# Another bank for each PSUM use of a fused two-layer transformer kernel

## The diff under test

The order of the items stays as it was and is now written out as a table; behind each @ stand the first banks of the item's uses. `sm` and `tm` are the mask products of the causal layer, formerly done inside `s` and `t`; a causal pair's use is now listed at its mask item. The rings are gone.

```diff
-RING_BANKS = {"att": range(0, 4), "rest": range(4, 7)}
...
+TABLE = """
+t00000 s0022 tm00000@2 sm0022@0 pv1113 load01 stats2 y10@1
+t00001 s0023 tm00001@2 sm0023@4 h111 var2
+t00010 s0030 tm00010@0 sm0030@3 pv0000 xh2
+t00011 s0031 tm00011@2 sm0031@0 n111@6
+t00020 s0032 tm00020@4 sm0032@1 pv0001 y11@3
+t00021 s0033 tm00021@4 sm0033@0 o10@2 o11@0
+t00030 s0100 tm00030@5 sm0100@3 pv0002 m001@2 out
+t00031 s0101 tm00031@5 sm0101@0 turn2@24 bias1
+t00100 s0102 tm00100@5 sm0102@1 pv0003 qk00@3
+t00101 s0103 tm00101@5 sm0103@1 h000 qk01@4 qk10@3
+t00110 s0110 tm00110@0 sm0110@5 pv0010 qk11@2
+t00111 s0111 tm00111@4 sm0111@0 n000@3 v10@6 res
+t00120 s0112 tm00120@0 sm0112@4 pv0011 v11@6
+t00121 s0113 tm00121@1 sm0113@3 var3
+t00130 s0120 tm00130@0 sm0120@5 pv0012 m010@4 xh3
+t00131 s0121 tm00131@0 sm0121@2 turn3@16 x_load xr_load
+t01000 s0122 tm01000@2 sm0122@4 pv0013 load10 fills0@06
+t01001 s0123 tm01001@0 sm0123@3 h001 stats0
+t01010 s0130 tm01010@4 sm0130@2 pv0100 var0
+t01011 s0131 tm01011@0 sm0131@3 n001@2
+t01020 s0132 tm01020@3 sm0132@0 pv0101 fills1@63
+t01021 s0133 tm01021@1 sm0133@4 xh0
+t01030 tm01030@4 s1000@0 pv0102 m011@2 res_load
+t01031 tm01031@5 s1001@0 turn0@36 bias0
+t01100 tm01100@4 s1002@1 pv0103 c@3
+t01101 tm01101@0 s1003@3 h010 low_c
+t01110 tm01110@3 s1010@5 pv0110 fills2@01
+t01111 tm01111@4 s1011@2 n010@6 qc@3
+t01120 tm01120@1 s1012@4 pv0111 kc@6 qr@3
+t01121 tm01121@1 s1013@4 split00 qs@0
+t01130 tm01130@5 s1020@3 pv0112 m100@5 split01 kr@6
+t01131 tm01131@3 s1021@0 ks@2
+t10000@5 s1022@3 pv0113 load11 v00@2 v01@6
+t10001@0 s1023@3 h011 turned0 turned1
+t10010@5 s1030@2 pv1000 y00@3 split10
+t10011@4 s1031@3 n011@0 split11 y01@3
+t10020@4 s1032@1 pv1001 o00@6
+t10021@3 s1033@0 o01@2
+t10030@3 s1100@5 pv1002 m101@1 var1
+t10031@4 s1101@1 xh1
+t10100@0 s1102@2 pv1003 turn1@45 taps
+t10101@0 s1103@3 h100 logits@2 g0@5
+t10110@1 s1110@3 pv1010 router@6 u0@0
+t10111@5 s1111@2 n100@4 hid0
+t10120@0 s1112@5 pv1011 fills3@23
+t10121@0 s1113@4 route
+t10130@4 s1120@4 pv1012 m110@2 g1@3
+t10131@0 s1121@1 u1@6
+t11000@4 s1122@1 pv1013 load00 down0@54
+t11001@2 s1123@0 h101 hid1
+t11010@4 s1130@2 pv1100 fills4@65
+t11011@2 s1131@0 n101@4 g2@5 u2@4
+t11020@1 s1132@5 pv1101 down1@40
+t11021@4 s1133@1 hid2
+t11030@4 s0000 sm0000@0 pv1102 m111@2 fills5@01
+t11031@5 s0001 sm0001@2 g3@4
+t11100@2 s0002 sm0002@0 pv1103 u3@1
+t11101@4 s0003 sm0003@2 h110 down2@06 hid3
+t11110@2 s0010 sm0010@4 pv1110 fills6@12
+t11111@3 s0011 sm0011@5 n110@1 down3@26
+t11120@3 s0012 sm0012@1 pv1111 conv@53 relu0
+t11121@0 s0013 sm0013@1 relu1 relu2 relu3
+t11130@3 s0020 sm0020@5 pv1112 m000@1 fills7@60
+t11131@4 s0021 sm0021@1 simple
+"""
...
+def item_of(word):
+
+    name, _, banks = word.partition("@")
+    kind = name.rstrip("0123456789")
+    return (kind, *(int(d) for d in name[len(kind):])), tuple(int(d) for d in banks)
+
+
+PLACED = [item_of(word) for word in TABLE.split()]
+ORDER = [item for item, _ in PLACED]
...
 def width_of(use):
-    return 2 if ring_of(use) == "att" else 1
+    return 2 if kind_of(use) in ("s", "t") else 1
...
-PLACE = {}
-_next = {ring: 0 for ring in RING_BANKS}
-for _u in RING:
-    _r = ring_of(_u)
-    PLACE[_u] = RING_BANKS[_r][_next[_r]]
-    _next[_r] = (_next[_r] + width_of(_u)) % len(RING_BANKS[_r])
+PLACE = {u: k for i, banks in PLACED for u, k in zip(uses_of(i), banks, strict=True)}
```

More of the change, by code:

```diff
@@ L72 @@
 R_COLS = 1088
-RING_BANKS = {"att": range(0, 4), "rest": range(4, 7)}
 BEHIND = 3
 TURNS = B + BEHIND - 1
-STEPS = 2 * 2 * 2 * TT * 2
-LEAD = 10
 NORMS = (2, 3, 0, 1)
[L84 to L92, removed]
 def group_of(G):
     return G // 4, G // 2 % 2, G % 2
[L100 to L106, removed]
[3 rows of a table removed]
[L110 to L116, removed]
@@ L119, in order @@
[L119 to L143, removed]
@@ L146 @@
-ORDER = order()
+TABLE = """
[9 more added lines that the diff above has]
+t00101 s0103 tm00101@5 sm0103@1 h000 qk01@4 qk10@3
@@ L155, in uses_of @@
     kind, *i = item
-    if kind in ("t", "s", "m", "n", "y"):
+    if kind in ("sm", "tm") or kind in ("s", "t") and i[0]:
+        return [(i[0], kind[0], *i[1:])]
+    if kind in ("m", "n", "y"):
         return [(i[0], kind, *i[1:])]
@@ L187, in reader_of @@
     return "act" if kind in ("f", "c", "qc", "kc", "t", "m", "logits", "router") else "dve"
-def ring_of(use):
-    return "att" if kind_of(use) in ("s", "t") else "rest"
 def width_of(use):
-    return 2 if ring_of(use) == "att" else 1
+    return 2 if kind_of(use) in ("s", "t") else 1
 RING = [u for i in ORDER for u in uses_of(i)]
@@ L650, in _ @@
                     kind, *i = item
-                    if kind == "t":
+                    if kind == "tm" or kind == "t" and i[0]:
                         layer, hf, g, kt, jp = i
@@ L825, in _ @@
                     kind, *i = item
-                    if kind == "s":
+                    if kind == "sm" or kind == "s" and i[0]:
                         layer, hf, pr, qt = i
@@ L1046, in channels @@
                             [xt(cc) for cc in range(CC)]).then_inc(ring_filled, 1)
[L1048 to L1071, removed]
                 def from_comp(use, at):
@@ L1079, in _ @@
                     if kind == "s":
[L1080 to L1084, removed]
+                        layer, hf, pr, qt = i
+                        causal = layer == 0
+                        use = (layer, "s", hf, pr, qt)
+                        keys = (qt + 1) * P if causal else S
+                        if (pr, qt) == (0, 0):
+                            wait_for(pe, stacked[hf], b, 24 if hf == layer else 12)
+                        wait_free(pe, b, use)
+                        for side in range(2):
+                            r = slice(side * SIDE, side * SIDE + PARTS)
+                            last = nc.tensor.matmul(pair(use)[:, side, 0:keys], q_stack[r, hf, pr, qt * P:(qt + 1) * P],
+                                                    k_stack[r, hf, pr, 0:keys], start=True, stop=not causal)
+                        if not causal:
+                            last.then_inc(ring_filled, 1)
+                    elif kind == "sm":
+                        layer, hf, pr, qt = i
+                        for side in range(2):
+                            last = nc.tensor.matmul(pair((layer, "s", hf, pr, qt))[:, side, qt * P:(qt + 1) * P], identb[:, :],
+                                                    mask_q[:, :], start=False, stop=True)
+                        last.then_inc(ring_filled, 1)
                     elif kind == "t":
                         layer, hf, g, kt, jp = i
-                        causal = layer == 0
                         use = (layer, "t", hf, g, kt, jp)
-                        q0 = span(causal, kt)
+                        q0 = span(layer == 0, kt)
                         pr = 2 * g + jp
@@ L1096, in _ @@
                             last = nc.tensor.matmul(pair(use)[:, side, q0:S], k_stack[r, hf, pr, kt * P:(kt + 1) * P],
[L1097 to L1103, removed]
+                                                    q_stack[r, hf, pr, q0:S], start=True, stop=layer == 1)
+                        if layer:
+                            last.then_inc(ring_filled, 1)
+                    elif kind == "tm":
+                        layer, hf, g, kt, jp = i
+                        for side in range(2):
+                            last = nc.tensor.matmul(pair((layer, "t", hf, g, kt, jp))[:, side, kt * P:(kt + 1) * P],
+                                                    identb[:, :], mask_k[:, :], start=False, stop=True)
                         last.then_inc(ring_filled, 1)
```

## The program it belongs to

```python
x = x + _L0_attn_ref(_layernorm(x), ...)      # queries and keys through gelu and rope, causal
x = x + _L0_ffn_ref(_layernorm(x), ...)       # router, 4 experts, depthwise convolution
x = x + _L1_attn_ref(_layernorm(x), ...)      # not causal
x = x + _L1_ffn_ref(_layernorm(x), ...)       # gelu(x @ 2048 patterns), top-k, ...
...
scores = jnp.einsum('bhqd,bhkd->bhqk', q, k) * scale
attn = softmax(scores)
out = jnp.einsum('bhqk,bhkd->bhqd', attn, v)
```

## The kernel as it stood

| | |
|---|---|
| time, median of 3 (range) | 8523.84 us (8515.62 to 8525.07) |
| profiled execution: time, span | 8563.02 us, 8561.2 us |
| TensorE matmul busy | 6808.2 us (80%) |
| VectorE / ScalarE / GpSimd busy | 4917.3 (57%) / 4308.8 (50%) / 1116.7 us (13%) |
| granted TensorE clock, mean | 0.861 |
| idle before `t` products (L1096) | 992.5 us, of it 786.6 behind ScalarE's exponential |
| idle before `s` products (L1059) | 201.3 us, of it 192.2 behind VectorE's maximum |

### One profiled run, no edit

One profiled execution on the slowest core, in us unless ns is written; L12 is line 12 of the kernel. 1 busy time (PEld: TensorE's weight loads), 2 busy tenths in 40 slices (PEclk: granted clock), 3 DMA queues, 4 the chain that ended last, 5 costly groups with the idle time before them and its releaser, 6 DMA issues. The chain is left out here.

```text
span 8561.2 us, 117629 instructions
## 1 busy us (share of the span) xinstructions
PE 6808.2 (80%) x37009; PEld 3527.4 (41%) x37009; DVE 4917.3 (57%) x8724; ACT 4308.8 (50%) x6027; POOL 1116.7 (13%) x876
## 2 busy tenths in 40 slices
PE   6888888888888888888888888888888888888612
PEld 3444444444444444444444444444444444444300
DVE  5555555555555555555555555555555555555578
ACT  4555555555555555555555555555555555555300
POOL 2011111111110011111111110111111111101100
PEclk8888888888888888888888888889888888888755
DMA  3222222222222322222223322222222222232302
GB/s 96 59 63 52 57 61 51 48 61 57 63 59 60 63 54 55 61 58 52 52 55 63 63 56 63 53 56 61 57 49 56 55 63 63 56 63 57 102 30 98
DMA packets 288895, 513.65 MB, mean 60 GB/s; under 512 B 35856, under 2 KB 91664, under 8 KB 287632
## 3 DMA queue, kind: packets, MB, share of 16 engines
q1 hardware_dynamic: 288144, 504.43, 26.6%
HBM read 303.22 MB, written 196.61 MB: 58 GB/s over the span
## 5 line engine op out<-in xcount | busy, mean ns | idle before, releaser
L832 DVE TENSOR_REDUCE neg_max<-ring 128x2 f32<-128x1024 f32 (+3 forms) x2176 | 2221.8, 1021 | 2218.0 <-PE ring L1069 1316.2
L659 ACT ACTIVATE probs<-ring 128x1024 f32<-128x1024 f32 (+3 forms) x2176 | 1877.5, 863 | 1888.3 <-PE ring L1096 973.7
L1096 PE MATMUL ring<-q_stack,k_stack 50*128 50x512 f32 (+3 forms) x4352 | 1075.6, 491 | 992.5 <-ACT probs L659 786.6
L1013 PE MATMUL o_bank<-probs,values 128*32 128x512 f32 (+3 forms) x8712 | 1217.3, 637 | 2.9 <-PEq L1217 2.9
L1096 PEld LDWEIGHTS ring<-q_stack,k_stack 50*128 50x128 f32 x4352 | 438.5, 198 | 1834.5 <-ACT probs L659 1022.4
L1036 PE MATMUL ring<-xt,wf 128*128 128x512 f32 x2240 | 1115.7, 644 | 0.7 <-ACT xt L1260 0.7
L1059 PE MATMUL ring<-k_stack,q_stack 48*128 48x512 f32 (+3 forms) x4352 | 932.5, 424 | 201.3 <-DVE neg_max L832 192.2
L611 POOL TENSOR_TENSOR rstd<-var_eps,half_neg 128x4 f32<-128x4 f32 x136 | 138.1, 1016 | 4582.5 <-DVE var_eps L887 4582.5
L1036 PEld LDWEIGHTS ring<-xt,wf 128*128 128x128 f32 x2240 | 441.8, 208 | 638.9 <-issue 486.8
L691 ACT ACT_TABLE_LOAD x272 | 349.0, 1283 | 649.4 <-PE ring L1036 649.4
L997 PE MATMUL ring<-xt_hi,wh 128*128 128x512 f32 x1224 | 583.1, 476 | 40.1 <-ACT probs L659 40.1
(11 more groups left out here) (195 smaller groups left out, 9272.9 us busy)
## 6 DMA issues: line engine op xcount, KB each, us to landing
qk_dram<-qk SPq DMA_DIRECT2D x272, 512.0 KB, 2.8
q_stack<-qk_dram SPq DMA_DIRECT2D x816, 128.0 KB, 4.9
k_stack<-qk_dram SPq DMA_DIRECT2D x816, 128.0 KB, 7.1
out<-x_in SPq DMA_DIRECT2D x35, 512.0 KB, 2.9
res_dram<-xr SPq DMA_DIRECT2D x34, 512.0 KB, 3.4
x_in<-in_x SPq DMA_DIRECT2D x34, 512.0 KB, 3.4
xr<-in_x SPq DMA_DIRECT2D x34, 512.0 KB, 5.4
x_in<-res_dram SPq DMA_DIRECT2D x34, 512.0 KB, 3.2
```

The source lines that it names most:

```text
L659: nc.scalar.activation(probs[:, u % 2, 2 * jp:2 * jp + 2, q0:S], pair(use)[:, :, q0:S], ACT.Exp, scale=SCALE).then_inc(freed(use), 1)
L832: nc.vector.tensor_reduce(neg_max[:, hf, g, qt, :, at], pair(use)[:, :, 0:keys], AX.X, ALU.max, negate=True).then_inc(freed(use), 1)
L1013: last = nc.tensor.matmul(o_bank[32 * j:32 * j + 32, q0:S], values[:, layer, kt, h * VW:h * VW + 32], probs[:, u % 2, j, q0:S], start=kt = ...
L1096: last = nc.tensor.matmul(pair(use)[:, side, q0:S], k_stack[r, hf, pr, kt * P:(kt + 1) * P], q_stack[r, hf, pr, q0:S], start=True, stop=no ...
```

## Measured

The edit saved 3.1% of the run time.

The kernel takes 8254.11 us (median of 4 runs, 8250.79 to 8272.53) against 8519.73 us for the kernel before (median of 4, 8513.03 to 8525.07). The ratio is 0.9693, 95% interval 0.9676 to 0.971: about 266 us less.

What follows compares the result with a forecast made beforehand. TensorE was taken to set the loop's pace, busy or waiting for a bank. Some 530 us of waits counted, almost half taken off, left about 290 us of gain: 8230 us predicted, range 8010 to 8440.

Steps and rivals of the forecast that it cites:

- The main cause: In the loop, `t` pairs wait for an exponential before refilling their predecessor's banks: 394.8 us in 4000 us, 312 waits.
- 0.7 us of a wait of 1.27 us: Part of each `t` wait for an exponential counted as gained, the rest moving before the weighing: 218 us in 4000 us.
- the forecast's own example: At t00000, a 2.60 us gap, weighing 1.58 us later; `t` and `s`, about 0.8 us, can run inside the gap.
- 530 us: Gain over a loop of about 8000 us, from 218 + 48 = 266 us in 4000 us, before the deduction.
- almost half taken off: Deduction for entries following their own predecessor, single uses sharing banks, and waits for maxima's transfer and merged heads; leaves about 290 us.
- a small term of 48 us in 4000 us: Half of the 96.9 us that TensorE waited for row maxima (DVE waits, 108 of them) counted as gained.
- The forecast's row: Clock of 0.51 after the 2.60 us gap; fewer long gaps may raise the clock, counted only in the range.
- The rival: Score pairs and single uses queue behind slow readers, about 1 us at eight places in 34 turns: some 8790 us; slower 0.11.

## Review

### Why the prediction was right

Forecast were 8230 us, between 8010 and 8440, and a gain with a chance of 0.83; measured were 8254 us.

**The main cause held.** The forecast said that the kernel lost time because each transposed score pair (`t`) went into the banks of the `t` pair before it and so waited for its exponential, above all where ScalarE had just run two gelus. These waits fell from 786.6 to 117.9 us over the span. Putting only them back into the new table gave 8572.0 us, the old time (ratio 1.0033 to the kernel before). Six of the 64 `t` pairs of a turn, those behind a block of ScalarE work, carry about half of the gain or more: moving only them in the old kernel gained 146 us of 266 us (ratio 0.983; each move also frees the `t` pair behind it), and chaining only them in the new one left 0.8% of the 3.1%.

**Part of each wait only moved, as forecast.** Every second step ends in a weighing (probabilities times values) that needs the same exponential, so the forecast counted 0.7 us of a wait of 1.27 us. Counted from the `t` pair before, the six pairs start 6.4 us a turn sooner, and the weighings behind them 2.9 us sooner. In a kernel that freed two more of the new table's pairs, the wait of 1.32 us before `t` went, and the weighing came at the same time after the previous `t` pair: 3.42 against 3.43 us. At the forecast's own example, the start of a turn, the gap of 2.60 us before `t` became 0.78 us there and 0.80 us before the weighing. But the next product now shares a bank with the plain score pair before it, and from the last `t` pair of a turn to the third of the next hardly anything is gained: 9.36 us before, 9.31 us after.

**The size was near, in part by luck.** 530 us were counted and almost half taken off, for pairs that still follow their own predecessor, for single uses that share banks, and for the waits that stay; no row gave the half. The first is small: 117.9 us of `t` waits behind exponentials are left. `t` waits for the transfer of the row maxima stayed in the main (157.9 us before, 124.1 after). With the single uses' old three-bank waiting put back the kernel kept its gain (ratio 0.9625). The larger part was not in the forecast: `t` pairs now wait 265.1 us for row maxima and plain score pairs (`s`) 186.4 us for exponentials, since each kind lands in banks that the other has just used. These waits are crossed, from one kind to the other's reader. In all, TensorE's idle time before `t` fell by 342 us (992.5 to 650.5), before `s` it rose by 50 and before the weighing by 48 us.

**What the forecast missed: the `s` pairs can undo the gain.** They were entered as a small term of 48 us in 4000 us. With only their old waiting put back into the new table (each `s` pair behind the row maximum of the one before) the kernel took 8544.5 us, ratio 0.9998: all of the gain was gone. Not all of that is waiting. Of the 298 us by which this kernel's profiled span exceeds that of the change, 127 are idle time (`s` waits for maxima rose from 40.6 to 164.6 us) and 171 are busy time, at a clock of 0.855 against 0.871. So the loss is no measure of what the `s` pairs themselves gain. Nor must they be free for any gain at all: with every `s` pair left as it was in the old banks, moving six `t` pairs gained 146 us, while `s` waits for maxima rose from 192.2 to 348.3 us. What freeing the `s` pairs alone gives in the old banks was not tried.

**The clock belonged in the sum.** It was left to the range. TensorE's busy time fell by 60 us for the same matmuls (clock 0.861 to 0.871), about a fifth of the 312 us between the profiled spans; the remaining 252 us are idle time. The forecast's row, a clock of 0.51 behind the gap of 2.60 us, was one turn: the gap is the same in 33 turns, and in the step behind it the clock was 0.50 to 0.58 in 16 of them and 1.00 in 15.

**The rival came true in part.** It was that pairs and single uses would queue behind each other's slow readers, about 1 us at eight places in each of 34 turns, or 272 us, which would make the kernel slower. Such waits came, some 174 us of them: `t` pairs wait 38.9 us for a split of activations, 28.1 us for the addition that makes the values, 21.7 us for one to the residual and 13.8 us for a gelu; `s` pairs wait 21.9 us for a split; single products wait 49.7 us for row maxima. The waits of `t` for exponentials that went were larger: 669 us.

Not settled: what the crossed waits cost in all. At one of the six steps they cost more than was gained: `t` waits 1.32 us there for a maximum and `s` 1.80 us for an exponential, and the weighing begins 4.85 us after the previous `t` pair, against 4.20 us before the change and 3.44 us with six pairs moved in the old banks. At another of the six (step 26 of 64) the exponential of the step before had ended at 4188.80 us and the copy of the heads at 4189.29 us, the weighing began at 4190.52 us, and 1.32 us of waiting for a maximum stood before `t`; neither place was tried by itself.

### What to carry to other kernels

Where TensorE fills buffers for two readers in turn, ask not only how many buffers there are, but whose reading each fill waits for: one buffer per kind ties every fill to the reader's last result, and a slow block of the reader then stops TensorE. Free the few fills behind such blocks first: six of 64 gave 146 us of 266 us here. Then look at the other kind, for the one that stays chained takes over part of the wait (192.2 to 348.3 us here), and at the banks that the two now share, for crossed waits are the price (265.1 and 186.4 us). And follow the same result to its next user before counting the gain: what another instruction needs anyway is only moved.

### What was not expected of the hardware

A short wait more can cost more in clock than in idle time. After the change TensorE waits 1.1 us in step 61 of the 64 steps of a turn, and step 62 ran at full clock in all of 33 turns, in 5.95 us. With each plain score pair (`s`) made to wait again for the row maximum of the one before, a second wait of 0.9 us followed, with one `t` pair between. In 6 of 33 turns the clock stayed at 1.00 and the step took 6.8 us, 0.9 us more; in the other 27 the clock fell and the step took 8.4 to 9.8 us.

The same wait does not always have the same effect. With the one wait of 1.1 us there and no second one, the clock fell in step 62 in 9 of 33 turns (7.3 us) of the kernel whose six `t` pairs were made to wait as before, and in 4 of 33 with all `t` pairs so. Before the change the gap of 2.60 us at the start of a turn was followed by a clock of 0.50 to 0.58 in 16 of 33 turns and of 1.00 in 15. What decides it is not shown.
